# Fourteen zero matmuls among the scores of query tiles 2 and 3 in an eight-core attention kernel

## The diff under test

Three `hot` steps are added to TensorE's list: six zero matmuls of 256 columns ahead of `s.3.0.0`, six behind `s.3.0.1`, and two ahead of `s.2.0.0`. Each takes all 128 rows and 128 columns of the array. Their kind is `t`, so all three write into the bank of the next step that uses banks 3 to 6, which is `turn.2` for each of them, after waiting until that bank is free. `turn.2` then overwrites it.

```diff
 PE_STEPS = """
     warm.8 xt.0 bound fold norm xt.1 A.0 xt.3 xt.2 A.1 A.2 turn.0 A.3 s.0.0.0 s.1.0.0 s.0.0.1 s.1.0.1 turn.1
-    s.3.0.0 s.3.0.1 s.2.1.0 s.2.1.1 s.3.1.0 s.3.1.1 s.2.0.0 turn.2 s.2.0.1 turn.3 shift.0 s.4.0.0 s.4.0.1 t.0.0
+    hot.6.t s.3.0.0 s.3.0.1 hot.6.t s.2.1.0 s.2.1.1 s.3.1.0 s.3.1.1 hot.2.t s.2.0.0 turn.2 s.2.0.1 turn.3 shift.0 s.4.0.0 s.4.0.1 t.0.0
```

## What the kernel has to compute

```
xn  = layernorm(x)                                  # x: 2 x 1024 x 256
q   = xn @ Wq;  c = xn @ Wkv_down                   # 16 heads of 16, latent 64
k   = c @ Wk_up;  v = c @ Wv_up
q, k: 12 of the 16 dimensions rotated (rope)
attn = softmax(q k^T / 4, causal) @ v
ffn  = quant_dequant(xn) @ quant_dequant(W).T       # fp8 per 128-element block
out  = x + attn + ffn
```

## Where the time went without the edit

| | |
|---|---|
| time, median of 3 runs | 61.9 us (61.82 to 62.2) |
| the profiled execution's own time | 61.96 us |
| its span on the slowest core (7) | 60.1 us |
| spans of the eight cores | 57.7 to 60.1 us |
| busy, core 7 | PE 89%, DVE 74%, POOL 66%, ACT 65% |
| chain that ended last | PE 65%, DVE 16%, DMA 6%, ACT 6% |
| mean granted TensorE clock, cores 0 to 7 | 0.885 0.886 0.938 0.885 0.911 0.886 0.885 0.886 |

### Profiler output for the unedited kernel

One profiled execution on the slowest core, in us unless ns is written; L12 is line 12 of the kernel. 1 busy time (PEld: TensorE's weight loads), 2 busy tenths in 40 slices (PEclk: granted clock), 3 DMA queues, 4 the chain that ended last, 5 costly groups with the idle time before them and its releaser, 6 DMA issues.

```text
span 60.1 us, 1814 instructions; the slowest of 8 cores (57.7 to 60.1 us)
## 1 busy us (share of the span) xinstructions
PE 53.4 (89%) x625; PEld 33.8 (56%) x625; DVE 44.8 (74%) x145; ACT 39.1 (65%) x76; POOL 39.8 (66%) x94
## 2 busy tenths in 40 slices
PE   2999999999863999999999998999999999979720
PEld 0335899799531657465547335444644677746400
DVE  4325799898999998677577898999996797445640
ACT  2985970987234913275345499879999998699400
POOL 4795508073699696009999007998149999999820
PEclk9999999999999955555555599999999999999999
DMA  0497840000000000000000000000000001000221
GB/s 0 143 326 94 250 136 0 0 0 11 0 0 0 11 0 0 0 0 0 0 5 11 0 0 0 0 0 0 11 0 0 0 11 42 1 0 11 43 54 34
DMA packets 2264, 1.79 MB, mean 30 GB/s; under 512 B 1232, under 2 KB 1872, under 8 KB 2256
## 3 DMA queue, kind: packets, MB, share of 16 engines
q1 hardware_dynamic: 1840, 1.43, 9.4%
q10 hardware_dynamic: 416, 0.26, 1.4%
HBM read 1.43 MB, written 0.26 MB: 28 GB/s over the span
## 4 chain that ended last, share of the span: by engine, by line
PE 65%; DVE 16%; DMA 6%; ACT 6%; issue 2%; SPq 1%; ACTq 0%; DVEq 0%
PE ps L1149 17%; PE ps L1077 12%; PE ps L1128 9%; DMA xs<-x 6%; PE ps L1034 5%; DVE block_max L882 4%; PE ps L1050 4%; DVE stats L806 4%; PE ps L1067 3%; PE ps L1091 3%; PE ps L1112 3%; PE ps L1181 2%; ACT probs L751 2%; ACT xt_sb L489 2%; PE ps L1160 2%
## 5 line engine op out<-in xcount | busy, mean ns | idle before, releaser
L882 DVE TENSOR_REDUCE block_max<-ps 128x2 f32<-128x512 f32 (+1 forms) x40 | 23.7, 633 | 4.0 <-PE ps L1077 3.6
L751 ACT ACTIVATE probs<-ps,exp_scale 128x1024 f32<-128x1024 f32 (+1 forms) x20 | 19.7, 1032 | 4.7 <-PE ps L1128 4.7
L1077 PE MATMUL ps<-qk 48*128 48x256 f16 (+1 forms) x80 | 13.5, 306 | 0.7 <-DVE block_max L882 0.7
L1149 PE MATMUL ps<-probs,v_sb 128*17 128x128 f32 (+1 forms) x216 | 11.3, 325 | 0.0
L1128 PE MATMUL ps<-qk 50*128 50x128 f16 (+1 forms) x108 | 9.9, 254 | 0.4 <-ACT probs L751 0.4
L600 POOL TENSOR_TENSOR scaled<-xc,qinv 128x256 f32<-128x256 f32 x8 | 4.8, 623 | 5.5 <-DVE qinv L942 5.5
L1077 PEld LDWEIGHTS ps<-qk 48*128 48x128 f16 x80 | 5.7, 106 | 3.6 <-DVE block_max L882 2.4
L1128 PEld LDWEIGHTS ps<-qk 50*128 50x128 f16 x108 | 5.1, 101 | 2.7 <-ACT probs L751 1.1
L1149 PEld LDWEIGHTS ps<-probs,v_sb 128*17 128x17 f32 x216 | 4.7, 97 | 3.2 <-issue 1.0
L620 POOL TENSOR_TENSOR quantized<-summed,raised 128x256 bf16<-128x256 f32 (+1 forms) x9 | 6.1, 696 | 0.2
L1034 PE MATMUL ps<-wfold,xt_sb 128*128 128x192 f32 x32 | 6.0, 331 | 0.1
(11 more groups left out here) (132 smaller groups left out, 106.1 us busy)
## 6 DMA issues: line engine op xcount, KB each, us to landing
xs<-x SPq DMA_DIRECT2D x3, 256.0 KB, 6.2
xs<-x SPq DMA_DIRECT2D x2, 128.0 KB, 3.4
weights<-wqkv ACTq DMA_DIRECT2D x1, 192.0 KB, 3.5
out<-out_sb SPq DMA_DIRECT2D x2, 64.0 KB, 2.2
table_sb<-table SPq DMA_DIRECT2D x1, 112.0 KB, 6.2
w_sb<-wffn SPq DMA_DIRECT2D x1, 64.0 KB, 5.9
out<-out_sb ACTq DMA_DIRECT2D x1, 64.0 KB, 3.1
out<-out_sb SPq DMA_DIRECT2D x2, 32.0 KB, 1.5
```

The lines of the kernel that those rows point to most:

```text
L751: nc.scalar.activation(probs[:, k % PR, :, 0:w].rearrange("p (g b) n -> p b g n", b=PAIR_HEADS), ps[:, low:high + 1:high - low, 0:PAIR_HEA ...
L882: nc.vector.tensor_reduce(block_max[:, i, bank_heads(b), u], words(e, PAIR_HEADS * n * P).rearrange("p (h n) -> p h n", h=PAIR_HEADS), axi ...
L1077: ins = nc.tensor.matmul(to[:, g * w:(g + 1) * w], qk[rows, i // CT, 1, g, q0:q0 + P], qk[rows, u, 0, g, 0:w], start=not has_diagonal, sto ...
L1149: ins = nc.tensor.matmul(ps[32 * h:32 * h + VC, O_BANK, at:at + n * P], v_sb[:, j + m, h, :], probs[:, k % PR, h, m * n * P:(m + 1) * n * ...
```

## Expected

VectorE was taken to bound the kernel at the zero matmuls, TensorE at low clock behind them. About 3.2 us gained less 0.4 us added work makes 2.8 us: 61.9 to about 59.2 us, between 58.0 and 61.9.

## On the chip

Change in run time: -6.0%.

The kernel with the fourteen zero matmuls takes 58.37 us (median of 4 runs, 58.28 to 59.58), against 61.93 us before (61.82 to 62.2). The ratio is 0.940, 95% interval 0.934 to 0.946: faster by 3.6 us. The spans of the eight cores were 57.7 to 60.1 us and are now 56.2 to 56.5 us.

What follows compares the result with a forecast made beforehand.

Steps and rivals of the forecast that it cites:

- What bounds the kernel where the change acts: At the zero matmuls VectorE, with TensorE idle 0.72 and 0.76 us; behind them TensorE, its clock at 1.2 GHz.
- Filling the thin stretch holds the clock: Whole-array zero matmuls fill the stretch where TensorE was about half busy (0.51 of 19 to 20 us); the clock then holds.
- The strongest way to the other side: Clock still falls on at least one core, in transposes and narrow score matmuls behind: 62.5 us; slower by over 1%: 0.17.
- The price of the added work: 14 x 256 added columns on TensorE: twelve nearly fit the gaps, the last two add about 0.25 us; 0.2 to 0.6 us.
- The gain of the clock: Behind the gaps, full clock saves until VectorE is full: its 24% slack gives about 3.2 us for 13.5 us.
- The slope between cores: Over core spans, 0.37 us per microsecond of low clock; up to 5.1 us for all 13.7 us, before VectorE takes over.

## Looking back

### Why the prediction was right, and which term was off

The main cause of the 3.6 us: TensorE's granted clock no longer falls to 1.2 GHz, where it was on core 7 from about 21 to 34 us. In 24 runs of the kernel before all 192 cores fell; with the change 31 of 32 stayed at 0.98 or more. With the fourteen matmuls cut to 16 columns each, the clock fell on all 32 cores and the kernel took 62.69 us against 62.0 before the change.

- **What bounds the kernel where the change acts.** The prediction said VectorE up to 19.5 us, with TensorE idle twice for 0.72 and 0.76 us, and TensorE behind that, because of its low clock. That held: the twelve matmuls in the two gaps delay nothing, and at full clock VectorE is busy 2.00 of 2.00 us where it was busy 1.52 at half clock (24 to 26 us of core 7).
- **Filling the thin stretch holds the clock.** It was expected as the likeliest case, and it came. But its reason was said too broadly. The prediction spoke of zero matmuls that fill the half-busy stretch with work of the whole array; when the same time was filled with matmuls on 32 by 32 of the array, TensorE was busy 2.00 of 2.00 us and 37 of 40 cores still fell. And not all of the filling is needed: the six in the second gap alone gave 58.30 us, ratio 0.947 to before, though one of their five runs took 62.01 us with two cores low; the six in the first gap alone gave 60.99 us, as 25 of 64 cores fell and one slow core is enough.
- **The strongest way to the other side**, a fall all the same on one core a little later, came with the change on one core of 32, in a short form (a mean clock of 0.97), and that run took 59.58 us. It is what happened with the first six alone, where a core fell at about 22 us, and in the short form, a core low for about 3.5 us and 1.3 us slower (57.1 against 55.8 us), in three of four runs with the pair taken out.
- **The price of the added work.** The forecast was 0.2 to 0.6 us, 0.4 in the sum, part of it for the twelve. The total is 0.4 to 0.5 us (spans of 56.2 with the last two and 55.8 without them, and 12.75 against 12.29 us over the stretch of VectorE's work behind the gaps), where 0.25 was forecast for these two, which stand on TensorE's path. The twelve fit their gaps and cost nothing. That the sum came out at 0.4 is in part luck.
- **The gain of the clock** is the term that was mis-sized. VectorE's slack, 24% of a 2 us stretch, times 13.5 us gave 3.2 us. Its idle time over the 16.20 us behind the gaps was 3.11 us, of which 0.38 is left, mostly the wait behind the last two zero matmuls. What the estimate left out is that VectorE's busy time shrinks as well, by 0.72 us, once its reductions follow one another without waits. Without those two matmuls the stretch takes 12.29 us and its idle time is 0.02. So the gross gain was 3.9 us (16.20 less 12.29) and not 3.2, and 58.4 us came out in place of 59.2.
- **The slope between cores**, 0.37 us of span for a microsecond of low clock, was rightly not carried to zero. Medians of cores, on two chips, were 59.8 us at a mean clock of 0.886, 57.4 at 0.937, and 55.8 at full clock without the pair. The first 6 to 7 us of low clock taken away save 2.4 us, the last 7 save 1.6.

The Trainium skill, "TensorE: Matmul & The Clock Gate", section "Why this matters for your kernels", advises against long idle gaps between bursts of matmuls, as throughput drops behind them. This case agrees in part: six matmuls of the whole array in the second gap alone took 3.7 us off the time. But the gaps here were short, 0.72 and 0.76 us, and the clock fell behind them, on core 6 of the kernel before at 18.4 us already, when only the first was over; and with the gaps filled by matmuls on 32 by 32 of the array TensorE had no gap from 17 to 19 us and the clock fell as well. Where the advice and these runs differ, the runs decide.

### What to carry to other kernels

Look at the granted clock by core and by slice before anything else: a stretch in which TensorE is 100% busy at 0.50 is bound by its clock, and its work alone would take less. Then look in front of the fall for gaps that wait on another engine; zero matmuls over the whole array, sized to the gap and no longer, cost nothing there, while the same ones behind the fall cost what they return. With several cores a filling has to hold the clock on every core in every run, so count cores, not runs, and expect the gain to stop where the next engine is full (here VectorE, busy 2.00 of 2.00 us).

### What the runs showed of the hardware

- Once fallen, the clock stayed at 1.2 GHz for 13 us on core 7 of the kernel before, although TensorE was busy for all of it (13.20 of 13.20 us from 21 to 34.2 us), mostly with transposes and with matmuls of 48, 50 or 64 rows or 17 columns:

```profile
21.00:34.20 13.20, 13.20 (x112) 7.58 (x111) 10.09 (x24) 5.52 (x9) 8.44 (x16) 0.50 0.01 2
```

Busy time in a profile and what keeps the clock up are not the same. Behind fourteen zero matmuls of the whole array in a row, begun at 21.0 to 21.8 us, the clock was back 1.4 to 4.3 us after their start on the five cores of the profiled execution that had fallen, at 25.6 us at the latest; in the profiled execution of the kernel before no core had it back ahead of 26.6 us. That agrees with a sentence of the Trainium skill, "TensorE: Matmul & The Clock Gate", section "What's actually happening": "the default state is throttled, and activity releases the throttle."

- The cores of one chip, with the same program and nearly the same timing, fell at 18.4 us in one case (core 6) and at 21 us in another (core 4) in the kernel before, and with the first six matmuls alone some fell and some did not in the same execution.
